# A third decay buffer in SBUF, decays two units ahead, and two products moved from GpSimd to VectorE

**Profile.** How to read it: one execution, slowest core, us unless ns; L and a number is a source line. 1 busy time by engine, 2 the same in 40 slices (tenths; PEclk the granted TensorE clock), 3 DMA queues, 4 the chain that set the end, 5 groups by cost and what they waited for, 6 DMA issues and landing times. The chain is left out here.

```text
span 174.3 us, 2625 instructions; the slowest of 8 cores (171.8 to 174.3 us)
## 1 busy us (share of the span) xinstructions
PE 130.8 (75%) x782; PEld 77.4 (44%) x784; DVE 132.6 (76%) x237; ACT 130.2 (75%) x296; POOL 124.0 (71%) x101
## 2 busy tenths in 40 slices
PE   6899975979672796972499438996496998799760
PEld 2145862567360373450265313661241675457530
DVE  5177299587849998849998975999999699945433
ACT  2516798999997579997596999556989369747932
POOL 0308733699699799999999999999999948501000
PEclk9999999659968589699569985899968799858985
DMA  4700737589949794066991004366000001000010
GB/s 52 236 4 5 183 50 196 188 166 220 215 98 246 187 211 104 7 119 173 196 229 46 0 6 69 79 91 132 14 0 4 0 0 30 2 4 19 26 32 15
DMA packets 10000, 15.91 MB, mean 91 GB/s; under 512 B 2561, under 2 KB 7297, under 8 KB 9986
## 3 DMA queue, kind: packets, MB, share of 16 engines
q1 hardware_dynamic: 9986, 15.75, 39.4%
HBM read 13.15 MB, written 2.59 MB: 90 GB/s over the span
## 5 line engine op out<-in xcount | busy, mean ns | idle before, releaser
L1232 DVE TENSOR_TENSOR_SCAN st<-dec,st 128x996 f32<-128x996 f32 (+2 forms) x40 | 73.6, 1859 | 10.0 <-ACT dec L896 9.3
L1090 POOL TENSOR_TENSOR yc<-st,bc_rep 128x992 f32<-128x992 f32 (+2 forms) x39 | 70.5, 1823 | 12.2 <-DVE st L1232 12.2
L896 ACT ACTIVATE dec<-dt_rep,head 128x248 f32<-128x248 f32 (+2 forms) x156 | 59.0, 421 | 8.8 <-DVE st L1232 8.7
L1069 POOL TENSOR_TENSOR st<-du_rep,bc_rep 128x992 f32<-128x992 f32 (+2 forms) x18 | 36.0, 1998 | 1.6 <-DMA bc_rep<-bc_rows 1.6
L596 PE MATMUL by_bank<-yc,mid 128*32 128x248 f32 (+2 forms) x320 | 25.7, 404 | 6.2 <-POOL yc L1090 6.2
L1215 DVE TENSOR_TENSOR st<-du_rep,by_bank 128x992 f32<-128x992 f32 (+2 forms) x18 | 17.8, 1010 | 0.9 <-PE by_bank L580 0.9
L502 PE MATMUL bank<-ht,wcx 128*128 128x248 f32 (+1 forms) x64 | 16.0, 402 | 1.3 <-ACT zs L844 1.3
L502 PEld LDWEIGHTS bank<-ht,wcx 128*128 128x128 f32 x64 | 12.5, 220 | 5.5 <-issue 2.3
L596 PEld LDWEIGHTS by_bank<-yc,mid 128*32 128x32 f32 x320 | 7.2, 118 | 17.4 <-POOL yc L1090 10.7
L905 ACT ACTIVATE rs<-mv,eps 128x2 f32<-128x2 f32 (+2 forms) x14 | 4.1, 294 | 10.7 <-DVE mv L1165 5.6
L641 PE MATMUL bank<-xm,tail 128*128 128x256 f32 (+3 forms) x18 | 7.5, 521 | 3.1 <-ACT u L832 2.3
(11 more groups left out here) (172 smaller groups left out, 235.6 us busy)
## 6 DMA issues: line engine op xcount, KB each, us to landing
dt_rep<-dt_rows SPq DMA_DIRECT2D x24, 124.0 KB, 4.0
du_rep<-du_rows SPq DMA_DIRECT2D x24, 124.0 KB, 4.3
bc_rep<-bc_rows SPq DMA_DIRECT2D x12, 186.0 KB, 4.4
tail<-in_tail SPq DMA_DIRECT2D x1, 800.0 KB, 6.3
dt_rows<-dtv SPq DMA_DIRECT2D x6, 124.0 KB, 3.4
du_rows<-duv SPq DMA_DIRECT2D x6, 124.0 KB, 2.7
bc_rep<-bc_rows SPq DMA_DIRECT2D x4, 156.0 KB, 3.3
dt_rep<-dt_rows SPq DMA_DIRECT2D x8, 62.0 KB, 2.9
```

The source lines that it names most:

```text
L896: last = activate(cols[:, j, 1:], times[:, j, :], ACT.Exp, scale=a_cols[:, J * k + j, n:n + 1])
L1069: tt(segments(s)[:, :, 1:], replicas(du_rep, c)[:, :, k, :], bc_of(c)[:, 0, n, :].unsqueeze(1).broadcast_to([P, J, CH[c]]), ALU.mult).then ...
L1090: tt(products_of(s), segments(s)[:, :, 1:], bc_of(c)[:, 1, n, :].unsqueeze(1).broadcast_to([P, J, CH[c]]), ALU.mult).then_inc(cmul_done, 1)
L1232: nc.vector.tensor_tensor_scan(states, dec[s % 2][:, 0:size], states, 0.0, ALU.mult, ALU.add).then_inc(scan_done, 1)
```

**Timings so far.**

- median of 3 runs (lowest, highest): 177.82 us (176.09, 178.27)
- profiled execution: 176.08 us, its span 174.3 us
- busy: PE, DVE, ACT, POOL: 130.8, 132.6, 130.2, 124.0 us
- POOL busy from 58 to 135 us: 76.10 of 77.00 us
- POOL busy from 135 to 174 us: 12.54 of 39.00 us
- DVE and ACT busy from 60 to 135 us: 66.22 and 63.61 of 75.00 us

**Computes.**

```python
# per batch element: 1024 tokens, 128 channels; DI = 256, DS = 16 states
h  = layernorm(x)
x_, z = split(h @ in_proj_w.T)
u  = silu(conv1d(x_, 4 taps))
dt, B, C = split(u @ x_proj_w.T);  dt = softplus(dt @ dt_proj_w.T + b)
A  = -exp(A_log)
# the scan, for each of 256 channels and 16 states
state_t = exp(dt_t * A) * state_{t-1} + (dt_t * u_t) * B_t
y_t     = sum_n state_t[n] * C_t[n]
x  = layernorm(2 * x + (y + u * D) * silu(z) @ out_proj_w.T)
# FFN: mix of three neighbours, nine small paths, argmax chooses one, layernorm twice
```

**Modification.** A third decay buffer is laid over `convr`, which only holds a constant row at the start; that tensor grows from one partition to 128 and lies in SBUF, where the other two lie in PSUM. From unit 10 on the three buffers take turns, so that units 10, 13, 16 ... 37 have their decays in SBUF. From half step 24 on ScalarE makes decays two units ahead, and waits for the scan three units back. The products with B of units 10 and 18 are made by VectorE, with B from the replicated rows in SBUF.

```diff
+DVE_ALSO = (10, 18)
+THIRD = 10
+AHEAD_AT = 12
 def on_dve(s):
-    return s < NG or s % NG in DVE_N
+    return s < NG or s % NG in DVE_N or s in DVE_ALSO
...
-        convr = sb("convr", [1, DC * DI])
+        convr_dec = sb("convr_dec", [P, DC * DI])
+        convr = convr_dec[0:1, :]
...
-        dec = [ps(f"dec{i}", [P, 1024]) for i in range(2)]
+        dec = [ps(f"dec{i}", [P, 1024]) for i in range(2)] + [convr_dec]
...
+        def decay_buffer(s):
+            return dec[s % 2 if s < THIRD else (s - THIRD + 2) % 3]
...
-                if s >= 2:
+                if 2 <= s < THIRD:
                     act.wait_ge(scan_done, s - 1)
+                elif s > THIRD:
+                    act.wait_ge(scan_done, s - 2)
...
-                if 0 < s < UNITS - 1:
-                    decays(s + 1, range(J // 2 * odd, J // 2 * (odd + 1)))
+                half = range(J // 2 * odd, J // 2 * (odd + 1))
+                if 0 < s < AHEAD_AT:
+                    decays(s + 1, half)
+                elif s == AHEAD_AT:
+                    decays(s + 1 + odd, range(J))
+                elif AHEAD_AT < s < UNITS - 2:
+                    decays(s + 2, half)
...
+                if s in DVE_ALSO:
+                    dve.wait_ge(bc_loaded[c], 16 * NP)
+                    tt(segments(s)[:, :, 1:], replicas(du_rep, c)[:, :, k, :],
+                       bc_of(c)[:, 0, n, :].unsqueeze(1).broadcast_to([P, J, CH[c]]), ALU.mult).then_inc(dve_prod, 1)
+                    return
...
-                nc.vector.tensor_tensor_scan(states, dec[s % 2][:, 0:size], states, 0.0, ALU.mult, ALU.add
+                nc.vector.tensor_tensor_scan(states, decay_buffer(s)[:, 0:size], states, 0.0, ALU.mult, ALU.add
```

More of the change, by code:

```diff
@@ L356, in segments @@
             return st[:, s % (ST_RING * NG), 0:J * (1 + t)].rearrange("p (j t) -> p j t", j=J)
+        def decay_buffer(s):
+            return dec[s % 2 if s < THIRD else (s - THIRD + 2) % 3]
         def decays_of(s):
             t = CH[s // W]
-            return dec[s % 2][:, 0:J * (1 + t)].rearrange("p (j t) -> p j t", j=J)
+            return decay_buffer(s)[:, 0:J * (1 + t)].rearrange("p (j t) -> p j t", j=J)
         def products_of(s):
@@ L401, in _ @@
             sp.dma_start(xt[:, 0:2, :], x_tok[:, 0:2, :]).then_inc(x_loaded[0], 16)
-            sp.dma_start(convr[:, :], convw_in.unsqueeze(0)).then_inc(convr_loaded, 16)
+            sp.dma_start(convr, convw_in.unsqueeze(0)).then_inc(convr_loaded, 16)
             sp.dma_start(head[:, 0:HEAD_FIRST], head_in[:, 0:HEAD_FIRST]).then_inc(head_loaded, 16)
@@ L417, in replicate_bc @@
                     sp.wait_ge(pool_prod, pool_made(W * (c - 1) - 1))
+                    sp.wait_ge(dve_prod, dve_made(W * (c - 1) - 1))
                     sp.wait_ge(cmul_done, W * (c - 1))
@@ L888, in decays @@
                     act.wait_ge(dt_loaded[c][k], 16 * NP)
-                if s >= 2:
+                if 2 <= s < THIRD:
                     act.wait_ge(scan_done, s - 1)
+                elif s > THIRD:
+                    act.wait_ge(scan_done, s - 2)
                 cols = decays_of(s)
-                if segs[0] == 0 and s % W < 2 and (c == 0 or CH[c] != CH[c - 1]):
+                if segs[0] == 0 and s % W < 2 + (c > 0) and (c == 0 or CH[c] != CH[c - 1]):
                     activate(cols[:, :, 0], zeros[:, :], ACT.Copy)
@@ L1061, in product_with_b @@
                 c, k, n = unit(s)
-                first = min(i for i in range(NG) if i not in DVE_N)
-                if n == first:
+                if s == min(i for i in range(s - n, s - n + NG) if not on_dve(i)):
                     pool.wait_ge(bc_loaded[c], 16 * NP)
```

**Effect.** Run time went up by 9.4%.

The changed kernel takes 194.07 us (median of 3 runs, 193.13 to 194.54) against 177.82 us: a ratio of 1.094 with a 95% interval of 1.089 to 1.100. It is slower by 16.3 us.

The account below looks back on a forecast made before the run. GpSimd was taken to set the pace from about 58 to 135 us. Exclusion at SBUF costs 17.8 + 2.4 + 2.6 less 4.7, 18.1 us; a third hidden leaves 12: 177.8 + 12 = 190 us, range 175.5 to 197.

Parts of the forecast that it names:

- GpSimd sets the pace: From about 58 to 135 us GpSimd runs without a gap: 22 products with C at 2.16 us, ten with B at 2.34.
- Exclusion: VectorE operations with two SBUF operands and GpSimd products shut each other out; hint: one took 940 ns, otherwise 334.
- Against it: Counter-evidence to mutual blocking at SBUF: VectorE's small product with two SBUF inputs ran inside a GpSimd cast at 0.32 us apiece.
- It is GpSimd that loses the time: If the engines exclude each other, GpSimd loses ten scans and two products of VectorE, less 4.7 us: 18.1 us.
- The sum: GpSimd's losses to VectorE's scans and products, less work taken off: 18.1 us, of which 12 remain after idle time, giving 190.
- 17.8 for wide scans: GpSimd loses eight full VectorE scans with two SBUF operands, 8 x 2.22 us.
- 2.4 for narrow ones: GpSimd loses two narrow VectorE scans with two SBUF operands, at about 1.2 us each.
- 2.6 for the two products: GpSimd loses VectorE's two new products, units 10 and 18, some 1.3 us each, an estimate from 1.16.
- The discount of a third: A third of the 18.1 us should fall into idle time at unit 10 and in the last, half-empty chunk, leaving 12.
- The 4.7 us taken off GpSimd: Two products leave GpSimd; unit 18's 2.3 us lies in its gapless stretch, unit 10's where GpSimd waits for scans.
- Decays two units ahead move nothing while GpSimd is full: Earlier decays fill VectorE's waits, 4.5 us of them for decays, without moving the time while GpSimd is full.
- The way to the other side: SBUF shared without loss, VectorE's waits vanish, GpSimd's 2.3 us per product come off whole: 177.8 - 3 = 175 us.

**Why the prediction was right, and which of its terms were off.**

The main cause, outright: a scan that reads both its decays and its products from SBUF doesn't run while GpSimd runs a product that reads SBUF. Each of the eight wide scans among the ten is thereby taken out of the overlap with GpSimd, for about 2 us. The proof is a pair of kernels that differ in one operand of those ten scans: with that operand in PSUM 175.9 us, with it in SBUF 193.0 us, where the kernel before took 176.6. With the SBUF buffer alone, in ScalarE's old order and without the moved products, the kernel took 193.5 us, a ratio of 1.095 to the kernel before, and the whole change has a ratio of 1.094.

- **GpSimd sets the pace between 58 and 135 us, so what shuts it out costs its full length.** Right. Of the blocks of units that can be dated, only those with such scans lose time. On the slowest core it is 0.0 us in the block of units before the first one and 16.9 us over the blocks with the eight wide ones, 2.1 us a scan, where one scan takes 2.22 us; by medians of all cores it is 1.7 us a scan on four of them and 2.0 on the other four.
- **Exclusion, inferred from one operation of VectorE that took 940 ns in place of 334 beside a GpSimd product.** Right. After the change a scan begun at 99.00 us waited for a GpSimd product that ended at 101.03, and the product behind it waited for the scan; a scan took 4.02 us on average, one of 7.83 us included, where 2.22 is its own length. The Trainium skill, page SBUF — State Buffer, section Who interferes with whom, says that a VectorE instruction with two SBUF inputs contends with a GpSimd one that reads SBUF and that the later one fully blocks; both orders are in this trace, the 4.13 us scan and the 2.98 us GpSimd product, and agree. The evidence before the change was thinner than this conclusion: the 940 ns operation has one wide SBUF input and two single columns, so it is not the case of two wide inputs, and no run here shows what held it up.
- **Against it, a small product of VectorE with two SBUF inputs that ran inside a GpSimd cast at 0.32 us apiece.** This was misread. The two products took 0.31 and 0.40 us. The cast that the first of them met took 0.54 us, and 0.30 to 0.31 us on the other seven cores of the same run. So there too one of the two seems to have waited.
- **It is GpSimd that loses the time.** Half right. In the records VectorE waits most: eight wide scans stand for 32.1 us in place of 17.8, 14.3 us of it waiting. GpSimd's products with C and with B grew by 24 x 0.26 and 10 x 0.33 us, some 10 us, and it then waits 7.8 us for the late scans. The end is the same, as each engine feeds the other: the scan needs GpSimd's product with B, and the product with C needs the scan.
- **The sum: 17.8 for wide scans, 2.4 for narrow ones, 2.6 for the two products, less 4.7, and a third of it hidden; 12 us in all, 190 us.** This is where terms were mis-sized; 16.3 us were lost. The discount of a third was wrong in its first half: in the block of unit 10, where GpSimd was thought to have idle time, 1.6 us were lost all the same, since the scan of unit 10 took 3.75 us and one of the two GpSimd products beside it was held up in turn (6.11 us for the two). In the last chunk it was right for the scans of the slowest core: both narrow ones with SBUF decays kept their 1.17 us (one of them took 1.40 to 1.59 us on three other cores). The two products cost GpSimd 0.87 us each and not 1.3. The 4.7 us taken off GpSimd are not there as time: with the products moved alone the kernel took 176.9 us against 176.6, ratio 1.0007. Half of them could not be: the prediction itself put unit 10's product into a wait of GpSimd's for a scan (3.4 us long once the product is gone), and yet took off both. And one scan was passed over by three GpSimd instructions on half of the cores, the slowest among them; some 2 us more were lost there, and the sum had no term for it. That the forecast of 190 came within some 4 us of the measured 194.1 is in part luck, since these errors go both ways.
- **Decays two units ahead move nothing while GpSimd is full.** Right within the bounds of these runs. With three PSUM buffers, the new order and the moved products the kernel took 175.9 us, ratio 0.9955 (0.993 to 0.998), 0.6 us by the medians and 0.8 by the ratio. That is what the rest of the change gave once the SBUF operands of the scans were gone. In that kernel the scans of two of the three buffers repeat one decay column, so it is a stand-in for a real third PSUM buffer, and the effect of the order alone was not run.
- **The way to the other side: the engines share SBUF without loss, 175 us.** Refuted for the sharing. Its 3 us were neither one moved product's 2.3 nor both products' 4.7, and that the kernel with three PSUM buffers took 175.9 us is no support for them: the gain there was under 1 us.

**What to carry to other kernels.**

Before a buffer of a VectorE operation is put in SBUF, count its SBUF inputs and look at what GpSimd does at that time: a second SBUF input beside a busy GpSimd can cost nearly the whole length of the operation, here 1.7 to 2.1 us for each of eight scans of 2.2 us. The waits that the new buffer removed did not make up for it. In the profile the sign is one line with two lengths, 2.22 and on average 4.02 us for one shape, with GpSimd's instructions stretched right behind it (4.21 us in place of 2.3 behind the 4.13 us scan). More lookahead isn't worth that exchange while GpSimd sets the pace: with all three buffers in PSUM the new order and the moved products together gave 0.8 us, a ratio of 0.9955 (0.993 to 0.998).

**What the runs showed that was not expected.**

- A VectorE scan that waits for GpSimd isn't served at the next boundary every time. On the slowest core the scan begun at 116.73 us stood for 7.83 us while GpSimd ran on through three more instructions without a gap; with the SBUF buffer alone one stood for 7.8 us at the same place. At other boundaries, at 101.03 us for one, the scan went first. The same scan went first on four cores of the very same run, as core 2 shows:

```profile
116.20 2.83 DVE L1253 TENSOR_TENSOR_SCAN st<-convr_dec,st 128x996 f32<-128x996 f32 x1
...
114.66 2.28 POOL L1085 TENSOR_TENSOR st<-du_rep,bc_rep 128x992 f32<-128x992 f32 x1
116.90 4.03 POOL L1106 TENSOR_TENSOR yc<-st,bc_rep 128x992 f32<-128x992 f32 x1
```

  There the product of 4.03 us waited for the scan, in place of the scan for three instructions. So the program's order does not settle it. What decides it no run here isolates.
- A scan that reads a single SBUF column over and over, with step zero, shuts GpSimd out as one that reads 996 different columns does: 193.0 us, a ratio of 1.092 to the kernel before, against the change's 1.094.
- Which GpSimd operations take part in the exclusion, beside its products of two SBUF tensors, was not tried. The cast of 0.54 us in place of 0.30 in the kernel before, beside a small product of VectorE with two SBUF inputs, suggests that one with a single SBUF input can.
